# ScalarE alone runs 23 rounds of a threshold search on whole-number keys (cross-attention and FFN kernel, 8 cores)

**Profiler page.** The page is one execution under the profiler, slowest core; times in us unless marked ns, Lnnn a source line. Parts: engine busy times, 40 slices in busy tenths (PEclk is TensorE's granted clock), DMA queues, the critical chain, the costliest instruction groups (busy, mean ns, idle before and its releaser), DMA issues.

```text
span 633.5 us, 11020 instructions; the slowest of 8 cores (625.8 to 633.5 us)
## 1 busy us (share of the span) xinstructions
PE 534.3 (84%) x3564; PEld 402.7 (64%) x3564; DVE 434.1 (69%) x1211; ACT 377.2 (60%) x714; POOL 302.6 (48%) x566
## 2 busy tenths in 40 slices
PE   0897989998899899989989989989989788867445
PEld 0365878567776777877868868777767666422132
DVE  2947652785877778687688688675677545589466
ACT  1392455568667757857857855865867455255510
POOL 2000155338547537727818726745854516334440
PEclk9995999799999999999999999999999898899958
DMA  8202020001002002002000001000730000000000
GB/s 224 82 2 100 2 100 2 2 22 80 2 0 101 2 1 101 1 1 100 2 2 34 2 2 34 1 2 1 241 133 2 0 2 0 0 1 1 1 0 17
DMA packets 5752, 22.16 MB, mean 35 GB/s; under 512 B 1216, under 2 KB 2368, under 8 KB 4288
## 3 DMA queue, kind: packets, MB, share of 16 engines
q1 hardware_dynamic: 5168, 20.88, 9.5%
q10 hardware_dynamic: 528, 0.59, 0.5%
HBM read 21.21 MB, written 0.26 MB: 34 GB/s over the span
## 4 chain that ended last, share of the span: by engine, by line
PE 32%; issue 27%; DVE 10%; POOLq 10%; ACT 8%; POOL 5%; DVEq 3%; ACTq 2%; DMA 1%; SPq 0%
PE pS L823 10%; PE pM L823 8%; PE pO L823 6%; PE pT L926 3%; ACT xp L637 3%; DVEq L1279 2%; ACTq L640 2%; ACT stage L603 1%; POOL kx L444 1%; DMA ident<-ident_in 1%; POOLq L453 1%; POOLq L547 1%; POOLq L487 1%; POOLq L455 1%; PE pT L1047 1%
## 5 line engine op out<-in xcount | busy, mean ns | idle before, releaser
L823 PE MATMUL pO<-pT_cross,v 128*128 128x256 f32 (+3 forms) x442 | 95.4, 368 | 0.0
L434 POOL TENSOR_SCALAR nat<-nat,minus_n,rstd_n 128x128 f32<-128x128 f32 x184 | 86.5, 485 | 4.1 <-issue 4.1
L823 PEld LDWEIGHTS pO<-pT_cross,v 128*128 128x128 f32 (+1 forms) x442 | 77.9, 191 | 8.6
L575 ACT ACTIVATE nat<-pM,gsp 128x256 f32<-128x256 f32 x82 | 36.1, 461 | 70.0 <-PE pM L823 68.1
L823 PE MATMUL pS<-kx,qk 128*128 128x512 f16 (+1 forms) x384 | 70.4, 333 | 7.8 <-POOL kx L444 6.6
L926 PE MATMUL pT<-ident,xp 128*128 128x128 f32 (+1 forms) x480 | 66.4, 278 | 11.8 <-DVE xp L1176 6.4
L637 ACT ACTIVATE xp<-pS,nmx,expscale 128x1601 f32<-128x1601 f32 x32 | 53.9, 1686 | 21.2 <-DVE nmx L1176 21.1
L926 PEld LDWEIGHTS pT<-ident,xp 128*128 128x128 f32 (+1 forms) x480 | 55.2, 143 | 15.8 <-DVE xp L1176 7.8
L823 PEld LDWEIGHTS pS<-kx,qk 128*128 128x128 f16 x384 | 34.7, 98 | 45.1 <-POOL kx L444 8.5
L1278 DVE TENSOR_REDUCE mx<-pS 128x1 f32<-128x1601 f32 x32 | 58.1, 1815 | 7.5 <-PE pS L823 7.3
L428 POOL TENSOR_TENSOR vare_n<-mv_q,eps_col 128x10 f32<-128x10 f32 x8 | 1.7, 209 | 123.0 <-DVE mv_q L1268 123.0
(11 more groups left out here) (275 smaller groups left out, 1159.6 us busy)
## 6 DMA issues: line engine op xcount, KB each, us to landing
wraw<-wg SPq DMA_DIRECT2D x8, 1024.0 KB, 5.0
wraw<-wp SPq DMA_DIRECT2D x8, 512.0 KB, 5.8
nat<-factors SPq DMA_DIRECT2D x1, 2048.0 KB, 8.5
nat<-ctx_t SPq DMA_DIRECT2D x2, 800.5 KB, 11.1
w16m<-wsyn SPq DMA_DIRECT2D x1, 1024.0 KB, 5.6
w16m<-wout SPq DMA_DIRECT2D x1, 1024.0 KB, 9.4
stage<-w_small ACTq DMA_DIRECT2D x1, 512.0 KB, 7.8
wraw<-w_small SPq DMA_DIRECT2D x2, 256.0 KB, 8.3
```

The lines of the kernel that those rows point to most:

```text
L434: i = pool.tensor_scalar(rows_[:, r, :], rows_[:, r, :], minus_n[:, r:r + 1], rstd_n[:, r:r + 1], ALU.add, ALU.mult)
L575: return act.activation(o, i, ACT.Copy, scale=scale)
L823: i = pe.matmul(o, a, b, start=first and n == 0, stop=last and n == len(pairs) - 1, skip_group_check=lax)
```

**Timings so far.**

| what, in the profiled execution (core 0) | us from the span's start |
|---|---|
| keys of tile 0 written by VectorE | 555.35 to 556.04 |
| ScalarE's 23 counts, first start | 556.10 |
| VectorE's search of tile 1 and its hidden rows end | 594.02 |
| VectorE's last 8 rounds for tile 0 | 605.24 to 622.1 |
| GpSimd adds the ternary W_out (L468) | 606.04 to 610.68 |
| TensorE, product of tile 1 (L1167) | 610.78 to 617.32 |
| TensorE, product of tile 0 (L1167) | 624.43 to 628.12 |
| TensorE idle | 594.74 to 610.78 |
| granted TensorE clock: 594 to 598; 600 to 616; 618 to 628 | 1.00; 0.50; 1.00 |

**Reference program.**

```
z = x_flat @ ternary_quant(W_syn).T + b_syn          # 256 x 1024 on a core
topv, _ = jax.lax.top_k(z, k)                        # k = 102
thresh = topv[:, -1:]                                # one threshold for each row
hidden = jnp.where(z >= thresh, jax.nn.relu(z), 0.0)
out = hidden @ ternary_quant(W_out).T + b_out
return layernorm(x + out, gamma, beta)
```

**Change tried.** Each round of the 23 is now three ScalarE instructions: the count with Sign, the Sign of the count against the wanted number, and an Identity that moves the negated bound up or down by half of the last step. The keys are the float's upper bits as whole numbers, shifted down by 8 bits on VectorE and converted to float in a second VectorE pass. VectorE turns the result back into the bits of a float with two one-column instructions before its 8 rounds. GpSimd has no part in the rounds; it adds the ternary W_out as soon as the keys are ready.

```diff
+        keys = big[:, 0:N]
+        least_col, less = sb("least_col", [P, 1]), sb("less", [P, 2, 1])
+        count, step, side = sb("count", [P, 2]), sb("step", [P, 2]), sb("side", [P, 1])
...
-            def bound_by_bits():
-
-                pool.memset(bound_bits[:, 0:1], 0)
-                pool.memset(bound_bits[:, 1:2], 1 << 14)
-                pool.memset(found[:], 0.0)
-                pool.memset(found_next[:], 1 << 13)
-                pool.drain().then_inc(bound_ready, 1)
-                for n in range(SCALAR_BITS):
-                    half, bit = divmod(VALUE_BITS - 1 - n, 16)
-
-                    pool.wait_ge(counted, n + 1)
-                    pool.tensor_scalar(step[:, 0:1], count[:, 0:1], N - 2 * TOPK + 1.0, 1 << bit, ALU.is_le, ALU.mult)
-                    pool.drain()
-                    pool.tensor_scalar(bound_bits[:, half:half + 1], step[:, 0:1], found_next[:], None, ALU.add)
-                    if bit == 0:
-                        pool.memset(bound_bits[:, 0:1], 1 << 15)
-                    pool.drain().then_inc(bound_ready, 1)
...
+            pool.memset(least_col[:], N - 2 * TOPK + 1.0)
+            pool.memset(less[:, 0, :], 0.5 - 2.0 ** (SCALAR_BITS - 1))
...
             ternary_less(flat(wout_sb), 1)
-            bound_by_bits()
+            pool.wait_ge(keys_ready, 1)
             straight_through(flat(wout_sb), 1, wout_ready)
...
             act.wait_ge(keys_ready, 1)
             for n in range(SCALAR_BITS):
-                act.wait_ge(bound_ready, n + 1)
-                act.activation(compared[0], zw[:, 0, :], ACT.Sign, bias=bound[:], scale=-1.0, accum_out=count[:, 0:1])
-                act.drain().then_inc(counted, 1)
+                act.activation(compared[0], keys, ACT.Sign, bias=less[:, n % 2, :], accum_out=count[:, 0:1])
+                act.drain()
+                act.activation(side[:], count[:, 0:1], ACT.Sign, bias=least_col[:])
+                act.drain()
+                act.activation(less[:, (n + 1) % 2, :], side[:], ACT.Identity, bias=less[:, n % 2, :],
+                               scale=-2.0 ** (SCALAR_BITS - 2 - n))
+                act.drain()
+            act.sem_inc(bound_ready, 1)
...
             biased(0)
-            ts(zw[:, 0, :].bitcast(U32), z[:, 0, :].bitcast(U32), (1 << (VALUE_BITS - SCALAR_BITS)) - 1, ALU.bitwise_or)
+            ts(zw[:, 0, :].bitcast(I32), z[:, 0, :].bitcast(I32), VALUE_BITS - SCALAR_BITS, ALU.arith_shift_right)
+            dve.drain()
+            dve.tensor_copy(keys, zw[:, 0, :].bitcast(I32))
             dve.drain().then_inc(keys_ready, 1)
...
-            dve.wait_ge(bound_ready, SCALAR_BITS + 1)
+            dve.wait_ge(bound_ready, 1)
+            ts(bound[:].bitcast(I32), less[:, SCALAR_BITS % 2, :], -1.0, ALU.mult)
+            dve.drain()
+            ts(bound[:].bitcast(I32), bound[:].bitcast(I32), VALUE_BITS - SCALAR_BITS, ALU.logical_shift_left,
+               1 << (VALUE_BITS - SCALAR_BITS - 1), ALU.bitwise_or)
+            dve.drain()
             for bit in reversed(range(VALUE_BITS - SCALAR_BITS)):
```

More of the change, by code:

```diff
@@ L23 @@
 U32 = mybir.dt.uint32
+I32 = mybir.dt.int32
 ALU = mybir.AluOpType
@@ L240, in build @@
         bound_bits = bound[:].bitcast(U16)
-        found, found_next = sb("found", [P, 1]), sb("found_next", [P, 1])
-        count, step = sb("count", [P, 2]), sb("step", [P, 2])
+        least_col, less = sb("least_col", [P, 1]), sb("less", [P, 2, 1])
+        count, step, side = sb("count", [P, 2]), sb("step", [P, 2]), sb("side", [P, 1])
         compared = [early[:, 24 * S:24 * S + N // 2].bitcast(BF16), pT_self[:].rearrange("p h t s -> p (h t s)")[:, 0:N // 2].bitcast(BF16)]
@@ L287, in build @@
         z_full, hid_ready, hidT_ready, out_ready = sem("z_full"), sem("hid_ready"), sem("hidT_ready"), sem("out_ready")
-        keys_ready, counted, bound_ready, round_done = sem("keys_ready"), sem("counted"), sem("bound_ready"), sem("round_done")
+        keys_ready, bound_ready, round_done = sem("keys_ready"), sem("bound_ready"), sem("round_done")
         y_full = sem("y_full")
```

**After the run.** The kernel needs nearly the same time, 0.39% less.

The changed kernel takes 634.03 us (median of 20 runs) against 636.75 us of the kernel before, timed beside it. The ratio is 0.9961, with a 95% interval of 0.9944 to 0.9977: about 2.5 us less, with 1.5 to 3.6 us in the interval. The medians are over all runs and differ by 2.7 us, while the ratio leaves out the runs in which the cores of one die ran slower. The forecast was 5 us less.

What follows compares the result with a forecast made beforehand. Tile 0's search was taken to bound the kernel, with VectorE idle 11.21 us. Terms -5.1 + 0.9 + 0.3 - 1.8 = -5.7 us, less 0.7 us for TensorE's clock, left 5.0 us saved: 631.7 us, range 628.3 to 635.5.

Steps and rivals of the forecast that it cites:

- 5.1 us: Tile 0's search on ScalarE: a round falls from 2.12 to about 1.90 us, so 23 rounds save 5.1 us.
- The keys' second pass: Ahead of the first round: by the first pass's 0.69 us and a drain, it costs about 0.9 us.
- the hand-over: After the last ScalarE round: VectorE's two one-column steps, less the shorter hand-over, cost 0.3 us.
- the price of a one-column step: In each ScalarE round: two one-column instructions replace the 0.88 us until the next bound, at 0.20 us each.
- The gaps behind the three drains: In each ScalarE round: the next instruction starts 0.07 us after a drain; 0.08 to 0.10 us allowed.
- The forecast's own way to end slower: ScalarE rounds: a dependent step with a bias costs about 0.55 us, not 0.28; round 2.44 us, kernel about 643.5 us.
- the clock's 0.7 us: TensorE idles before the fillers, its clock at 0.50 slows tile 0's transposes and product; over 3 us possible, 0.7 taken.
- VectorE's last 8 rounds: GpSimd's addition of W_out leaves this stretch, so the first two rounds' bound updates shorten; gives back 1.8 us.
- The bottleneck: The search of tile 0 bounds the kernel; VectorE sits idle for 11.21 us until GpSimd's last bound.
- some 9 us: TensorE's product of tile 1 runs this much earlier, and TensorE then idles until the filler matmuls.

**Why the forecast of 5 us came out at half.**

**The cause of the outcome.** Tile 0's threshold is searched in 23 rounds on ScalarE (a count, then the next bound), then in 8 rounds on VectorE. The stretch in which the change acts, from tile 0's bias add to the last add of the output, took 76.89 us before and 75.17 us after in the mean of the cores. The gain is small because a search round on ScalarE alone is hardly shorter than one on ScalarE and GpSimd: 2.05 us against 2.14 us, taken over 22 rounds (45.13 and 47.03 us). The wait for GpSimd's bound, 0.88 us in a round, became two ScalarE steps on one column at 0.36 us from start to start, and 0.07 us ahead of them. Over the search that is 1.9 us less, where the forecast had 5.1 us. The keys' second pass and the hand-over took 1.17 us of it back, so tile 0's search up to VectorE's part gave only 51.21 - 50.48 = 0.73 us. The other 1.76 us came from VectorE's 8 rounds, and a longer tail behind them, from tile 0's hidden rows to the last add, took 0.77 us.

**The step that failed: the price of a one-column step.** The forecast had 0.20 us for each, from a copy that reads neither a bias nor a scale column, and a round of 1.90 us. The two steps of a round each read a bias column, and took 0.29 us. With both replaced by copies without a bias column, on the same drains, in a kernel that leaves out the making of the bound, they took 0.20 us, a round took 1.86 us, and the kernel 630.37 us, a ratio of 0.9883. That is the forecast's term, and more of it. So 2 x 0.09 us in each of 23 rounds, 4.1 us, is what the 0.20 us left out. The gaps behind the three drains, put at 0.08 to 0.10 us, took 0.07 us and gave about 1.1 us of it back; so the rounds saved about 3 us less than forecast. The forecast's own way to end slower was this same step with a bias, at 0.55 us from start to start; it took 0.36 us. (Its 643.5 us for that case is 643.6 us without the clock's 0.7 us, and 644.3 us with it.) The trace of before had this price: two Sign passes over 1024 columns took 2.00 us without a column operand, two Identity or Copy passes 2.19 us with one, and two Identity passes 2.37 us with two.

The Trainium skill, page "ScalarE: Activation LUTs", section "What ACT_TABLE_LOAD costs", states this price: 186 ns plus 0.833 ns a column without pointer operands, and about 93 ns more for each `[128,1]` pointer operand, that is a bias or scale read from a column. The runs agree: 0.20 us without and 0.29 us with one, on one column.

**The terms that held in size.** The second pass over the keys was to cost 0.9 us and cost 0.77 us. The hand-over after the 23 rounds was to cost 0.3 us; the time from the 23rd count to VectorE's rounds grew by 0.40 us, and as it holds a round that is 0.09 us shorter, the hand-over cost about 0.5 us. VectorE's last 8 rounds were to give 1.8 us and gave 1.76 us. The clock was to take 0.7 us, and the tail grew by 0.77 us; on the six cores whose product of tile 0 ran at the full clock it grew by 0.64 us. The bottleneck was named rightly: VectorE was idle for 11.21 us before its last rounds, and still for 9.20 us after. With the rounds at their measured 1.9 us and the forecast's other terms as they were, the sum is -1.9 + 0.9 + 0.3 - 1.8 + 0.7 = -1.8 us, where the stretch became 1.72 us shorter. The timed runs show 2.5 us, with 1.5 to 3.6 us in the interval.

**A term that was right in size and wrong in kind.** The forecast gave the 1.8 us of VectorE's rounds to GpSimd's adds of W_out being gone from there. With the rounds on ScalarE and the adds put back behind them, VectorE's 8 rounds took 15.66 us; of the 1.76 us only 0.51 us came back. In the kernel before the first add began at 606.04 us and VectorE's two-input update was due at 606.88 us, so it waited out most of a 2.3 us add and took 1.52 us. With the adds put back, GpSimd had no notes of its own to make ahead of them and VectorE converted the bound first, so the adds started 0.45 us ahead of VectorE's first count and not 0.80 us behind it. That update was then due when the add was almost over and took 0.27 us; the 8 rounds were 1.25 us shorter than before with the same adds beside them. How much such a pair costs hangs on when the two meet. The Trainium skill, page "SBUF — State Buffer", section "SBUF: two separate sides", calls the ports that VectorE and GpSimd share an exclusive lock that an instruction holds to its end, and names VectorE instructions with two SBUF inputs among those that need it. The ends agree: with the adds put back, 608.19 us for the update against 608.17 us for the add, and 610.49 against 610.48 us.

**The early adds bring nothing as they stand.** Put ahead of the rounds in the kernel before, they left the time where it was (636.62 us beside 636.36 us, ratio 0.9994, 0.9971 to 1.0017); there the first count also came 0.6 us later, because the adds met VectorE's key pass and the first bound was made behind them. With the adds late again in the changed kernel, the stretch took 74.87 us on six of the cores, less than seven of the eight cores of the changed kernel took (74.75 to 75.58 us). The reason is TensorE. Its product of tile 1 waited for the sum of W_out. With the sum early it waited for ScalarE's copies of the hidden rows instead, which come behind the 23 rounds, and began 0.33 us after VectorE's last rounds did, not 5.54 us. Counted from tile 0's bias add it came 5.9 us earlier, where the forecast had some 9 us. Then TensorE idled for 5.67 us, and its granted clock fell from 1.00 to 0.50 (2.4 to 1.2 GHz). Three filler matmuls (their results are not used; they keep TensorE busy) ran at that clock until 620.27 us, although the hidden rows of tile 0 were coming from 618.49 us on. With fillers behind all eight of VectorE's rounds the clock stayed at 1.00 and the tail was 8.77 us again on six cores. There the stretch took 74.37 us, 0.5 us less than with the adds late: with the idle time filled, the early adds do give something, though the timed runs (633.74 us) can't tell it. The forecast named this as a loss of 0.7 us; it had not set it against what the adds gave.

The Trainium skill, page "TensorE: Matmul & The Clock Gate", section "What's actually happening", calls the throttled clock the default and activity what releases it. The windows agree: 0.50 in the idle stretch, 1.00 where the fillers followed the product.

**What stays open.** The timed ratio of the changed kernel, 0.9961, is a little better than the stretch's 1.72 us, which would be 0.9973. The interval holds both, and no run here tells whether 0.8 us came from elsewhere. In the changed kernel, with the adds late, and with the fillers alike, two neighbouring cores ran tile 0's product in 4.46 us instead of 3.69 us, at a granted clock of 0.81 where the others had 1.00; their tail was 9.9 to 10.0 us in the changed kernel and 9.66 us in the other two. What lowers the clock there is not shown.

**What to carry to other kernels.**

When a wait on another engine is replaced by instructions of one's own, price each by a row with the same operands: on ScalarE a bias or scale that is a column costs 0.09 us per instruction here, almost half of a one-column step, and a chain of short steps pays it every time. Look at when a GpSimd pass meets a two-input VectorE instruction, not only whether it does, since the same two adds cost 1.76 us in one place and 0.51 us in another. If a matmul moves ahead in time, fill the idle stretch that opens behind it, or the clock takes the gain back where it hurts.

**What was not expected of the hardware.**

A chain of dependent one-column ScalarE instructions with a drain between costs no more than their own durations and 0.07 us each: 0.27 us from start to start without a bias column, 0.36 us with one. The interference between VectorE and GpSimd goes both ways: in the kernel before with the adds ahead of the rounds, GpSimd's memsets of one column took 0.43 us instead of 0.10 us while VectorE's 1024-column key pass ran, and the key pass, begun before the add had ended, took 0.93 us on one core and 1.38 us on another. Where the add had ended first it took its 0.69 us.
